# Cross attention and a routed feed-forward block on eight cores: four engine orders changed around the end of the attention

## The chip, the cores and the metric

The kernel runs on all 8 cores of one Trainium2 chip, each core on one of the 8 sequences of the batch, with no exchange between them. The metric is the device time in microseconds of the slowest core, as the median of several runs. Engines: PE (TensorE, products and transposes), ACT (ScalarE), DVE (VectorE), POOL (GpSimd) and SP (SyncE, which only issues DMAs here).

## The reference

For each sequence of 256 tokens and 128 features:

```
x = x + attention(layernorm(x), ctx)       # 16 heads of width 8, softmax over 256 keys, w_o, b_o
h = layernorm(x)
scores = sigmoid(h @ router.T)             # 16 experts
sc = scores + e_bias
group score = sum of the best two sc in each of 4 groups; keep the best 2 groups
keep the best 4 experts of them; weights = scores / sum(scores) * 2.5
routed = sum over experts of weight * (silu(h @ gate.T) * (h @ up.T)) @ down.T   # width 64 each
shared = (silu(h @ sh_gate.T) * (h @ sh_up.T)) @ sh_down.T                        # width 128
x = x + routed + shared
```

All 16 experts are computed for every token; those that are not chosen get weight zero.

## The kernel before

The 256 tokens are two tiles of 128 (`t` = 0, 1). The kernel is written as one list of calls for each engine (from line 600 on for PE, behind the helpers for the others), and each list is the order in which that engine works; semaphores alone tie the engines together. An engine that waits at one call holds everything behind it.

**Attention.** It runs over 16 units `u`, each two heads' rows of a tile; units 0 to 7 are tile 0, units 8 to 15 tile 1. `scores(q)` fills four PSUM banks with the scores of four units. DVE's `maxima(u)` adds the mask, negates and writes `sco` to SBUF with the row maxima `mx`. For most units POOL's `shift(u)` takes the maximum off; for units 0, 4, 8, 12 and 15 ACT's `early_exps(u)` does shift and exponential at once. PE's `turn(u)` transposes the unit (L476) into one of two banks, ACT's `keep_prob(u)` moves it to SBUF, with the exponential where that is still to be done. `turn(u)` waits for `keep_prob(u-2)`, since it writes the same bank. `weigh(q)` (L497) multiplies four units with the values, once the last `keep_prob` of the four is done; `keep_o(q)` copies the result; `turn_o(q)` transposes it back into the bank `ps_c`, `over_sums(q)` on DVE divides by the sums, `turn_back(t)`, `keep_o_t(t)` and `project_o(t)` apply w_o, and `residual(t)` (L959) adds x and the bias that POOL's `add_bias` has prepared.

**Second norm.** `variance2` in three steps, `centre2`, POOL's `rsqrt2(t)` (a power, L321), `half_rstd`, PE's `turn_x(t)`, ACT's `keep_x2(t)` (rounded part) and DVE's `low_x2(t)` (the rest). The norm's factor is applied to the products, not to x.

**Feed-forward.** Its 10 stages `i` are five parts for each tile: part 0 is the shared expert and the router, parts 1 to 4 hold four experts each. `gate_up(i)` is three products (high x high, low x high, high x low, L554 to L558); the weights are split into `gate_up_high` by ACT's `high_weights(p)` and `gate_up_low` by POOL's `low_weights(p)`. Then `silu(i)` on ACT, `hidden(i)` on DVE (gate times up), `weigh_hidden(i)` on DVE or POOL (times the routing weight; stage 9 has `weigh_up` and `gated_up` on DVE in their place), `turn_hidden(i)` on PE, `keep_hidden(i)` on ACT (stage 5 on DVE), `project_down(i)` on PE. `gate_up(i)` from stage 4 on writes a bank that `hidden(i-3)` or an earlier one must have read. `tanh(t)` on ACT reads the router's part of stages 0 and 5; `routing(t, step)` has 13 steps on DVE, ten of which are needed for the weights `e_w`, the last three for the factor `e_rec` of `result(t)`. Each step waits for the one before it. `silu_table` is a call of ACT that loads the table with silu, ahead of the first `silu`; tanh is in that table and in the one before.

**Order around the change.** PE did `turn(14)`, `turn(15)`, `gate_up(0)`, `turn_o(2)`, both halves of `weigh(3)`, `gate_up(1)`, `turn_o(3)`, `gate_up(2)`, `turn_back(1)`, `gate_up(3)`, `turn_hidden(0)`, `project_o(1)`, `turn_hidden(1)`. DVE did the first eight norm and routing calls of tile 0, with `over_sums(2)` and `over_sums(3)` among the routing steps, and `residual(1)` and its statistics after the last of them.

Of the kernel before, what the change touches and what calls it, by code (L numbers as in the profile page):

```python
# [129 lines left out]
def build(nc, x, bias, front, w_q, mask, middle, w_gate_up, w_down, out):  # L130
# [5 lines left out]
    with es:  # L136
# [153 lines left out]
        def _(pool):  # L290
# [60 lines left out]
            half_bias()  # L351
            add_bias()
            shift(1)
            shift(2)
            low_weights(0)
            shift(3)
            shift(5)
            shift(6)
            shift(7)
            shift(9)  # L360
            shift(10)
            low_weights(1)
            shift(11)
            shift(13)
            low_weights(2)
            shift(14)
            rsqrt2(0)
            low_weights(3)
            low_weights(4)
            weigh_hidden(2)  # L370
            rsqrt2(1)
# [5 lines left out]
        def _(pe):  # L377
# [225 lines left out]
            turn_xn(0)  # L603
            turn_xn(1)
            project_k(1)
# [40 lines left out]
            gate_up(0)  # L646
            turn_o(2)
            weigh(3, range(EARLY))
            weigh(3, range(EARLY, PER_QUAD))
            gate_up(1)  # L650
            turn_o(3)
            gate_up(2)
            turn_back(1)
            gate_up(3)
            turn_hidden(0)
            project_o(1)
            turn_hidden(1)
            project_down(0)
            gate_up(4)
            turn_x(1)  # L660
            turn_hidden(2)
            project_down(1)
            gate_up(5)
            gate_up(6)
            turn_hidden(3)
            turn_hidden(4)
            project_down(2)
            gate_up(7)
            gate_up(8)
            turn_hidden(5)  # L670
            project_down(3)
            gate_up(9)
            turn_hidden(6)
            project_down(5)
            turn_hidden(7)
            project_down(4)
            turn_hidden(8)
            project_down(6)
            turn_hidden(9)
# [5 lines left out]
        def _(act):  # L685
# [96 lines left out]
            lay_wk(0)  # L782
            lay_wk(1)
            lay_wq(0)
            lay_wq(1)
            high_of_k(0)
            keep_xn(1)
            high_of_q(0)
            high_of_k(1)
# [5 lines left out]
            high_of_q(3)  # L795
            high_weights(1)
            keep_prob(0)
            values()
# [12 lines left out]
            high_weights(3)  # L811
# [17 lines left out]
            silu(0)
# [415 lines left out]
```

How the kernel before makes its waits and increments, by code:

```python
        @block.sync  # L275
        def _(sp):
            sp.dma_start(x_in[:].rearrange("p t d -> p (t d)"), x).then_inc(x_loaded, 16)
            sp.dma_start(wq_in[:], w_q).then_inc(wq_loaded, 16)
            sp.dma_start(mask_in[:], mask).then_inc(mask_loaded, 16)
            sp.dma_start(mid_sb[:], middle).then_inc(mid_loaded, 16)
            for n, cols in enumerate(GATE_UP_HALVES):
                sp.dma_start(gate_up_t[:, cols], w_gate_up[:, cols]).then_inc(gate_up_loaded[n], 16)
            sp.dma_start(down_t[:].rearrange("p c d -> p (c d)"), w_down).then_inc(down_loaded, 16)
            for t in range(TT):
                sp.wait_ge(y_ready, t + 1)
                sp.dma_start(out[:, t, :], y_sb[:, t, :]).then_inc(stored, 16)
            sp.wait_ge(stored, 16 * TT)
# [1 line left out]
        @block.gpsimd  # L289
        def _(pool):
            nc.gpsimd.memset(zeros[:], 0.0).then_inc(zeros_ready, 1)
            nc.gpsimd.memset(ident[:], 0.0).then_inc(pool_const, 1)
            pool.wait_ge(pool_const, 1)
            nc.gpsimd.affine_select(out=ident[:], in_=ident[:], compare_op=ALU.not_equal, fill=1.0, base=0,
                                    pattern=[[-1, P]], channel_multiplier=1).then_inc(ident_ready, 1)
            nc.gpsimd.memset(neg_half[:], -0.5).then_inc(pool_const, 1)
# [4 lines left out]
            nc.gpsimd.memset(bias_scale[0:2 * GROUPS], scale).then_inc(bias_const, 1)  # L301
            nc.gpsimd.memset(v_ext[:], 0.0).then_inc(pool_const, 1)
            pool.wait_ge(pool_const, 3)
```

## Time and profile before

| | |
|---|---|
| median of 3 runs | 48.45 us (48.37 to 48.55) |
| the profiled execution | 48.37 us, of which the span from first to last instruction is 46.6 us on the slowest core |
| spans of the cores | 45.9 to 46.6 us |
| granted TensorE clock | 1.000 on all cores |
| busy share of the span | PE 89%, PEld 70%, DVE 70%, ACT 70%, POOL 52% |

Times in the rows are microseconds from the start of the span, on the slowest core. An instruction's duration is longer than the distance to the next one on its engine, since the end of one overlaps the start of the next; a row with "x2" covers both. Because the shares are averages over stages with different limits, the stages have to be read one by one.

### The profile page before, as it was taken

How to read it: one execution, taken by the hardware profiler on the slowest of the kernel's cores; microseconds unless marked ns; L12 is line 12 of the kernel's file. 1: busy time of each engine (PE TensorE's matmuls, PEld its weight loads, DVE VectorE, ACT ScalarE, POOL GpSimd, SP SyncE). 2: the span in 40 equal slices, each digit the busy share in tenths (PEclk: the TensorE clock that was granted, in tenths of full speed). 3: DMA queues.
4: the chain of work that ended last, by engine and by line, in shares of the span. 5: the costliest groups of instructions: out<-in, count | busy, mean ns of one | idle time of the engine just before them, and what ended most of it. 6: DMA issues, size and time to landing. Idle time of an engine off the chain costs nothing.

```text
span 46.6 us, 1171 instructions; the slowest of 8 cores (45.9 to 46.6 us)
## 1 busy us (share of the span) xinstructions
PE 41.7 (89%) x381; PEld 32.7 (70%) x381; DVE 32.4 (70%) x170; ACT 32.5 (70%) x78; POOL 24.4 (52%) x38
## 2 busy tenths in 40 slices
PE   2999979999999799999998999998899999999800
PEld 1334549776959578878768798874589888899700
DVE  1403954799979959979971821899998999994020
ACT  0561944908998999999879989999457648385000
POOL 3940410700799999799999795003939000560000
PEclk9999999999999999999999999999999999999999
DMA  0087679998930000000000000000000000000102
GB/s 0 0 282 193 45 170 245 237 249 329 380 135 16 0 14 0 0 0 0 0 0 0 14 0 0 7 0 0 0 0 0 14 0 0 0 0 0 56 0 63
DMA packets 1478, 2.85 MB, mean 61 GB/s; under 512 B 176, under 2 KB 960, under 8 KB 1472
## 3 DMA queue, kind: packets, MB, share of 16 engines
q1 hardware_dynamic: 1296, 2.57, 19.9%
q10 hardware_dynamic: 176, 0.20, 1.2%
q8 instruction: 3, 0.05, 0.5%
q14 instruction: 3, 0.02, 0.2%
HBM read 2.65 MB, written 0.13 MB: 60 GB/s over the span
## 4 chain that ended last, share of the span: by engine, by line
PE 52%; DVE 14%; POOL 10%; ACT 8%; DMA 8%; issue 3%; DVEq 0%
PE ps_e L476 13%; DMA x_in<-x 8%; POOL sco L315 7%; PE ps_o L497 7%; PE ps_e L575 5%; DVE sco L920 5%; PE ps_c L593 4%; PE ps_o L593 4%; PE ps_s L554 3%; PE ps_s L558 3%; PE ps_s L555 3%; ACT L773 3%; PE ps_s L457 2%; ACT prob L723 2%; POOL rstd L309 2%
## 5 line engine op out<-in xcount | busy, mean ns | idle before, releaser
L315 POOL TENSOR_TENSOR sco<-sco,mx 128x512 f32<-128x512 f32 x11 | 11.2, 1037 | 3.0 <-DVE mx L920 3.0
L476 PE MATMUL ps_e<-ident,sco 128*128 128x128 f32 x64 | 9.1, 278 | 0.6 <-POOL sco L315 0.3
L476 PEld LDWEIGHTS ps_e<-ident,sco 128*128 128x128 f32 x64 | 6.9, 141 | 1.9 <-issue 0.9
L340 POOL TENSOR_TENSOR gate_up_low<-gate_up_t,gate_up_high 128x512 fp32r<-128x512 f32 (+1 forms) x5 | 5.9, 1182 | 3.6 <-ACT gate_up_high L747 3.6
L723 ACT ACTIVATE prob<-ps_e 128x512 f32<-128x512 f32 x11 | 6.3, 595 | 0.4 <-PE ps_e L476 0.3
L920 DVE CUSTOM_DVE_ANT_0 sco<-ps_s,mid_sb 128x256 f32<-128x256 f32 x16 | 5.8, 419 | 0.8 <-PE ps_s L457 0.8
L920 DVE CUSTOM_DVE_ANT_0 sco<-ps_s,mask_in 128x256 f32<-128x256 f32 x16 | 5.7, 420 | 0.3 <-PE ps_s L457 0.3
L760 ACT ACTIVATE g_act<-ps_s,rstd 128x256 f32<-128x256 f32 (+1 forms) x10 | 4.5, 454 | 1.8 <-PE ps_s L558 1.7
L382 PE MATMUL ps_s<-zeros 128*128 128x512 bf16 (+1 forms) x12 | 4.4, 561 | 0.9 <-POOL zeros L291 0.9
L348 POOL TENSOR_TENSOR hid_w<-hid,e_w 128x256 f32<-128x256 f32 x4 | 2.8, 721 | 4.0 <-DVE e_w L1033 3.9
L497 PE MATMUL ps_o<-prob,v_ext 128*32 128x128 f32 x128 | 4.8, 276 | 0.0
L713 ACT ACTIVATE sco<-sco,mx 128x256 f32<-128x256 f32 x10 | 4.5, 504 | 0.1
L554 PE MATMUL ps_s<-gate_up_high,x_high 128*128 128x512 f32 (+2 forms) x11 | 4.6, 416 | 0.0
L779 ACT COPY hid_t<-ps_e 128x256 f32<-128x256 f32 (+1 forms) x9 | 3.2, 360 | 1.8 <-PE ps_e L575 1.7
L497 PEld LDWEIGHTS ps_o<-prob,v_ext 128*32 128x32 f32 x128 | 3.7, 109 | 0.6 <-issue 0.3
L558 PE MATMUL ps_s<-gate_up_high,x_low 128*128 128x512 f32 (+2 forms) x11 | 3.9, 356 | 0.0
L382 PEld LDWEIGHTS ps_s<-zeros 128*128 128x128 bf16 x12 | 1.6, 144 | 3.2 <-issue 2.2
L555 PE MATMUL ps_s<-gate_up_low,x_high 128*128 128x512 f32 (+2 forms) x11 | 3.9, 353 | 0.0
L575 PE MATMUL ps_e<-ident,hid_w 128*128 128x128 f32 x16 | 3.0, 281 | 0.2 <-DVE hid_w L1079 0.2
L721 ACT COPY prob<-ps_e 128x512 f32<-128x512 f32 x5 | 2.9, 586 | 0.2 <-PE ps_e L476 0.2
L1055 DVE TENSOR_TENSOR hid<-g_act,ps_s 128x256 f32<-128x256 f32 x7 | 2.8, 414 | 0.1
L747 ACT CAST gate_up_high<-gate_up_t 128x512 fp32r<-128x512 f32 (+1 forms) x5 | 2.9, 571 | 0.0
(132 smaller groups left out, 90.6 us busy)
## 6 DMA issues: line engine op xcount, KB each, us to landing
gate_up_t<-w_gate_up SPq DMA_DIRECT2D x1, 768.0 KB, 10.6
down_t<-w_down SPq DMA_DIRECT2D x1, 576.0 KB, 11.5
gate_up_t<-w_gate_up SPq DMA_DIRECT2D x1, 392.0 KB, 8.7
mid_sb<-middle SPq DMA_DIRECT2D x1, 328.5 KB, 6.1
front_sb<-front ACTq DMA_DIRECT2D x1, 192.0 KB, 3.7
x_in<-x SPq DMA_DIRECT2D x1, 128.0 KB, 3.5
mask_in<-mask SPq DMA_DIRECT2D x1, 128.0 KB, 3.4
out<-y_sb SPq DMA_DIRECT2D x2, 64.0 KB, 1.6
```

The lines of the kernel that those rows point to most:

```text
L315: nc.gpsimd.tensor_tensor(sco[:, u, at], sco[:, u, at], mx[:, u, at].unsqueeze(2).to_broadcast([P, len(heads), S]), ALU.subtract).then_inc ...
L340: nc.gpsimd.tensor_tensor(gate_up_low[:, cols], gate_up_t[:, cols], gate_up_high[:, cols].bitcast(f32), ALU.subtract).then_inc(weights_low, 1)
L382: nc.tensor.matmul(bank[:, 0:cols], zeros[:].to_broadcast([P, P]), zeros[:].to_broadcast([P, cols]), start=True, stop=True)
L476: last = nc.tensor.transpose(ps_e[u % 2][:, at:at + P], sco[:, u, n, k * P:(k + 1) * P], ident[:])
L497: last = nc.tensor.matmul(ps_o[r * ROWS:(r + 1) * ROWS, n * P:(n + 1) * P], v_ext[:, k, h, :], prob[:, u, n, k, :], start=(k == 0), stop=( ...
L554: nc.tensor.matmul(out, x2_high[:, t, :], gate_up_high[:, cols], start=True, stop=False)
L555: nc.tensor.matmul(out, x2_high[:, t, :], gate_up_low[:, cols], start=False, stop=False)
L558: last = nc.tensor.matmul(out, x2_low[:, t, :], gate_up_high[:, cols], start=False, stop=True)
L575: last = nc.tensor.transpose(turn_banks[i % 2][:, m * P:(m + 1) * P], src[:, t, c * P:(c + 1) * P], ident[:])
L713: last = nc.scalar.activation(sco[:, u, n, :], sco[:, u, n, :], ACT.Exp, bias=mx[:, u, n:n + 1], scale=-1.0)
L723: last = nc.scalar.activation(prob[:, u, early:2].rearrange("p n k s -> p (n k s)"), ps_e[u % 2][:, early * S:2 * S], ACT.Exp, scale=-1.0)
L920: nc.vector.tensor_tensor_reduce(out=sco[:, u, n, :], in0=ps_s[u % PER_QUAD][:, n * S:(n + 1) * S], in1=mask_of[tile_of(u)], scale=-1.0, s ...
```

## The change

It moves calls within the lists of PE, ACT, DVE and POOL; no call is added, removed or altered, and SP's list of DMAs stays.

- PE: `project_k(1)` between the two transposes of the input. `gate_up(0)` behind `weigh(3)`. `turn_o(3)` ahead of `gate_up(1)`, `turn_back(1)` ahead of `gate_up(2)`, `project_o(1)` ahead of `gate_up(3)`. `turn_hidden(1)` and `(2)` behind `gate_up(6)`. Later stages in another order.
- ACT: the weights are laid out in another order. `values` ahead of `keep_prob(0)`. `high_weights(3)` and `(4)` behind `keep_prob(4)` and `(5)`; `early_exps(8)` behind `keep_prob(7)`. `tanh(0)` behind the table load and `silu(0)`. `keep_o_t(1)` ahead of `silu(1)`, `keep_x2(1)` ahead of `silu(3)`, `keep_hidden(1)` behind `silu(5)`.
- DVE: `over_sums(2)` and `(3)` ahead of the first routing step of tile 0; `residual(1)`, the statistics, `centre2(1)`, `hidden(1)`, `hidden(2)` and `low_x2(1)` among the routing steps of tile 0; the last three routing steps of tile 0 near the end.
- POOL: `half_bias` and `add_bias` among the shifts, `low_weights(0)` behind `shift(6)`, `(1)` behind `shift(13)`, `(2)` behind `rsqrt2(0)`; `rsqrt2(1)` ahead of `weigh_hidden(2)`.

POOL:

```diff
-            half_bias()
-            add_bias()
             shift(1)
             shift(2)
-            low_weights(0)
             shift(3)
             shift(5)
             shift(6)
+            low_weights(0)
             shift(7)
             shift(9)
+            half_bias()
             shift(10)
-            low_weights(1)
             shift(11)
             shift(13)
-            low_weights(2)
+            low_weights(1)
+            add_bias()
             shift(14)
             rsqrt2(0)
+            low_weights(2)
             low_weights(3)
             low_weights(4)
+            rsqrt2(1)
             weigh_hidden(2)
-            rsqrt2(1)
             weigh_hidden(3)
```

PE:

```diff
             turn_xn(0)
+            project_k(1)
             turn_xn(1)
-            project_k(1)
...
             turn(15)
-            gate_up(0)
             turn_o(2)
             weigh(3, range(EARLY))
             weigh(3, range(EARLY, PER_QUAD))
+            gate_up(0)
+            turn_o(3)
             gate_up(1)
-            turn_o(3)
+            turn_back(1)
             gate_up(2)
-            turn_back(1)
+            project_o(1)
+            turn_hidden(0)
             gate_up(3)
-            turn_hidden(0)
-            project_o(1)
-            turn_hidden(1)
             project_down(0)
+            turn_x(1)
             gate_up(4)
-            turn_x(1)
-            turn_hidden(2)
-            project_down(1)
             gate_up(5)
             gate_up(6)
+            turn_hidden(1)
+            turn_hidden(2)
+            gate_up(7)
             turn_hidden(3)
+            project_down(1)
+            gate_up(8)
             turn_hidden(4)
             project_down(2)
-            gate_up(7)
-            gate_up(8)
             turn_hidden(5)
+            gate_up(9)
             project_down(3)
-            gate_up(9)
             turn_hidden(6)
+            turn_hidden(7)
             project_down(5)
-            turn_hidden(7)
             project_down(4)
             turn_hidden(8)
+            turn_hidden(9)
             project_down(6)
-            turn_hidden(9)
             project_down(7)
```

ACT:

```diff
             lay_wk(0)
+            lay_wq(0)
+            high_of_k(0)
+            lay_wq(1)
+            high_of_k(1)
+            high_of_q(0)
             lay_wk(1)
-            lay_wq(0)
-            lay_wq(1)
-            high_of_k(0)
             keep_xn(1)
-            high_of_q(0)
-            high_of_k(1)
             high_of_q(1)
...
             keep_prob(4)
+            high_weights(3)
             keep_prob(5)
-            early_exps(8)
+            high_weights(4)
             keep_o(0)
             keep_prob(6)
             keep_prob(7)
-            high_weights(3)
+            early_exps(8)
             early_exps(12)
...
             keep_prob(15)
-            tanh(0)
             silu_table()
             keep_o(3)
             silu(0)
+            tanh(0)
+            keep_o_t(1)
             silu(1)
-            high_weights(4)
             silu(2)
-            keep_o_t(1)
             keep_hidden(0)
-            keep_hidden(1)
+            keep_x2(1)
             silu(3)
-            keep_x2(1)
             silu(4)
-            keep_hidden(2)
             tanh(1)
             silu(5)
+            keep_hidden(1)
             silu(6)
+            keep_hidden(2)
+            silu(7)
             keep_hidden(3)
-            silu(7)
             keep_hidden(4)
```

DVE:

```diff
             low_x2(0)
+            over_sums(2)
             half_rstd(0)
+            over_sums(3)
             routing(0, 0)
             routing(0, 1)
             routing(0, 2)
-            over_sums(2)
+            hidden(0)
             routing(0, 3)
             routing(0, 4)
+            residual(1)
             routing(0, 5)
+            variance2(1, 0)
             routing(0, 6)
-            hidden(0)
+            variance2(1, 1)
             routing(0, 7)
+            centre2(1)
+            hidden(1)
+            variance2(1, 2)
+            hidden(2)
             routing(0, 8)
-            over_sums(3)
+            low_x2(1)
             routing(0, 9)
-            routing(0, 10)
-            hidden(1)
-            hidden(2)
+            half_rstd(1)
+            add_shared(0)
             weigh_hidden(1)
-            residual(1)
-            variance2(1, 0)
-            variance2(1, 1)
-            centre2(1)
-            variance2(1, 2)
-            add_shared(0)
             hidden(3)
-            low_x2(1)
+            routing(1, 0)
             hidden(4)
-            half_rstd(1)
+            routing(1, 1)
+            hidden(5)
+            routing(1, 2)
+            hidden(6)
             weigh_hidden(4)
...
             routing(1, 8)
-            hidden(7)
+            routing(0, 10)
             routing(1, 9)
+            weigh_hidden(6)
             keep_hidden(5)
-            weigh_hidden(6)
             hidden(8)
+            routing(1, 10)
             weigh_up(9)
-            add_shared(1)
-            routing(1, 10)
             gated_up(9)
             routing(1, 11)
+            add_shared(1)
+            routing(0, 11)
+            routing(0, 12)
             result(0)
```

## Rows read from the trace of the kernel before

**Rows 1.** The profiled core in the view of spans and granted clocks.

```profile
core 3: 46.6 us, clock 1.000
```

**Rows 2.** Busy us of each engine by stretch: PE, PEld, DVE, ACT, POOL; clock; DMA.

```profile
15.00:20.00 5.00, 4.70 (x67) 3.75 (x65) 4.48 (x26) 5.00 (x12) 4.71 (x6) 1.00 0.01 3
...
30.00:32.00 2.00, 1.99 (x12) 1.22 (x8) 1.83 (x13) 1.88 (x6) 0.00 (x0) 1.00 0.00 0
32.00:34.00 2.00, 1.58 (x9) 1.21 (x10) 1.93 (x9) 1.14 (x4) 1.83 (x2) 1.00 0.00 0
34.00:37.00 3.00, 3.00 (x22) 2.65 (x21) 2.71 (x12) 2.11 (x7) 1.36 (x3) 1.00 0.03 5
```

**Rows 3.** Chain that ended last: start us, us, engine, tile or line.

```profile
28.97 1.27 ACT L773
...
33.12 0.63 DVE hid_w L1079
...
33.79 0.44 PE ps_e L575 x2
...
42.75 1.35 PE ps_c L593 x12
```

**Rows 4.** Timeline of ACT, front: start us, us, engine, line, operation, tiles.

```profile
8.19 0.47 ACT L696 ACTIVATE k_high<-ps_e,low_k 128x256 fp32r<-128x256 f32 x1
8.55 0.37 ACT L701 ACTIVATE q_high<-ps_o,low_q 128x128 fp32r<-128x128 f32 x1
```

**Rows 5.** Timeline of POOL, up to 19 us.

```profile
8.53 0.64 POOL L329 TENSOR_TENSOR x_bias<-x_in,mid_sb 128x256 f32<-128x256 f32 x1
...
13.91 0.78 POOL L340 TENSOR_TENSOR gate_up_low<-gate_up_t,gate_up_high 128x272 fp32r<-128x272 f32 x1
14.65 4.03 POOL L315 TENSOR_TENSOR sco<-sco,mx 128x512 f32<-128x512 f32 x4
```

**Rows 6.** Timeline of ACT, 15 to 20 us.

```profile
15.00 1.06 ACT L723 ACTIVATE prob<-ps_e 128x512 f32<-128x512 f32 x2
...
16.92 0.61 ACT L747 CAST gate_up_high<-gate_up_t 128x512 fp32r<-128x512 f32 x1
17.43 0.59 ACT L721 COPY prob<-ps_e 128x512 f32<-128x512 f32 x1
...
18.41 0.91 ACT L713 ACTIVATE sco<-sco,mx 128x256 f32<-128x256 f32 x2
```

**Rows 7.** Timeline of PE: `weigh(1)`.

```profile
20.74 1.08 PE L497 MATMUL ps_o<-prob,v_ext 128*32 128x128 f32 x32
```

**Rows 8.** Timeline of DVE: `residual(0)`.

```profile
25.47 0.29 DVE L959 TENSOR_TENSOR x<-ps_c,x_bias 128x128 f32<-128x128 f32 x1 [1.22 <-PE ps_c L525]
```

**Rows 9.** Timeline of ACT around the table load.

```profile
28.19 0.58 ACT L721 COPY prob<-ps_e 128x512 f32<-128x512 f32 x1
...
30.37 0.35 ACT L729 COPY o_raw<-ps_o 128x256 f32<-128x256 f32 x1
```

**Rows 10.** Timeline of PE: `weigh(3)`, and `turn_hidden(8)` near the end.

```profile
28.63 1.54 PE L497 MATMUL ps_o<-prob,v_ext 128*32 128x128 f32 x32
...
41.70 0.38 PE L575 MATMUL ps_e<-ident,hid_w 128*128 128x128 f32 x2
```

**Rows 11.** Timeline of DVE from the first routing step on.

```profile
28.98 0.17 DVE L1000 TENSOR_SCALAR sig<-r_tanh 128x16 f32<-128x16 f32 x1 [1.02 <-ACT r_tanh L753]
...
33.03 0.70 DVE L1079 TENSOR_TENSOR hid_w<-hid,e_w 128x256 f32<-128x256 f32 x1
33.66 0.28 DVE L959 TENSOR_TENSOR x<-ps_c,x_bias 128x128 f32<-128x128 f32 x1
...
36.42 0.42 DVE L1079 TENSOR_TENSOR hid_w<-hid,e_w 128x256 f32<-128x256 f32 x1
...
39.75 0.17 DVE L1033 SCALAR_TENSOR_TENSOR e_w<-e_rep,sig_rstd 128x16 f32<-128x16 f32 x1
```

**Rows 12.** Timeline of POOL: `low_weights(4)`, and what it waited for.

```profile
32.17 1.28 POOL L340 TENSOR_TENSOR gate_up_low<-gate_up_t,gate_up_high 128x512 fp32r<-128x512 f32 x1 [3.57 <-ACT gate_up_high L747]
```

More of the change, by code:

```diff
@@ L795, in _ @@
             high_of_q(3)
+            values()
+            keep_prob(0)
             high_weights(1)
-            keep_prob(0)
-            values()
             early_exps(4)
@@ L818, in _ @@
             keep_prob(11)
+            early_exps(15)
             keep_prob(12)
-            early_exps(15)
             keep_prob(13)
+            keep_x2(0)
             keep_o(2)
-            keep_x2(0)
             keep_prob(14)
             keep_prob(15)
-            tanh(0)
             silu_table()
@@ L1125, in _ @@
             maxima(12)
+            over_sums(0)
             maxima(13)
-            over_sums(0)
             maxima(14)
@@ L1140, in _ @@
             routing(0, 2)
-            over_sums(2)
+            hidden(0)
             routing(0, 3)
             routing(0, 4)
+            residual(1)
             routing(0, 5)
+            variance2(1, 0)
             routing(0, 6)
-            hidden(0)
+            variance2(1, 1)
             routing(0, 7)
+            centre2(1)
+            hidden(1)
+            variance2(1, 2)
+            hidden(2)
             routing(0, 8)
-            over_sums(3)
+            low_x2(1)
             routing(0, 9)
-            routing(0, 10)
-            hidden(1)
-            hidden(2)
+            half_rstd(1)
+            add_shared(0)
             weigh_hidden(1)
-            residual(1)
-            variance2(1, 0)
-            variance2(1, 1)
-            centre2(1)
-            variance2(1, 2)
-            add_shared(0)
             hidden(3)
-            low_x2(1)
+            routing(1, 0)
             hidden(4)
-            half_rstd(1)
+            routing(1, 1)
+            hidden(5)
+            routing(1, 2)
+            hidden(6)
             weigh_hidden(4)
-            routing(1, 0)
-            routing(1, 1)
-            routing(1, 2)
-            hidden(5)
             routing(1, 3)
             routing(1, 4)
-            routing(0, 11)
             routing(1, 5)
             routing(1, 6)
-            hidden(6)
+            hidden(7)
             routing(1, 7)
-            routing(0, 12)
             routing(1, 8)
-            hidden(7)
+            routing(0, 10)
             routing(1, 9)
+            weigh_hidden(6)
             keep_hidden(5)
-            weigh_hidden(6)
             hidden(8)
+            routing(1, 10)
             weigh_up(9)
-            add_shared(1)
-            routing(1, 10)
             gated_up(9)
             routing(1, 11)
+            add_shared(1)
+            routing(0, 11)
+            routing(0, 12)
             result(0)
```

## The prediction

> **What bounds the kernel now.** I read the spans of the cores first, then the busy times by stage, the chain of waits, and last the timelines of the four engines around each edit. The profiled core is the slowest of the eight, 46.6 us at a granted clock of 1.000 [rows 1]. By stage the reader is to see three regimes. From 15 to 20 us ACT and POOL are full (5.00 and 4.71 of 5 us) [rows 2]: the attention is paced by them. From 30 to 34 us DVE is nearly full (1.83 and 1.93 of 2 us) and PE pauses (1.58 of 2 us at the end) [rows 2]. From 34 us on PE is full (3.00 of 3) and DVE at 2.71 of 3 [rows 2]. The chain of waits says where one regime turns into the next: the table load (28.97, 1.27 us), then `keep_o(3)` and `silu(0)`, DVE's routing, `weigh_hidden(1)` (33.12, 0.63 us), `turn_hidden(1)` on PE at 33.79, and from there PE alone down to the last product, 42.75 + 1.35 = 44.10 [rows 3]. So the end is: when `turn_hidden(1)` starts, plus 10.31 us of PE.
>
> **The front (PE, ACT).** `project_k(1)` between the two transposes fills a wait of PE, about 0.1 us. On ACT the 128x256 copy of `lay_wk(1)` and `keep_xn(1)` move behind `high_of_q(0)`. Before, `high_of_k(1)` stood there with a pitch of 0.36 us [rows 4]; the two that replace it take about 0.35 and 0.2. So `high_of_q(1)` starts at about 8.6 where it started at 8.55, and DVE, whose packing and maxima follow it without a gap, starts them when it did. I count 0, bounds -0.1 and +0.1.
>
> **The middle (POOL, ACT).** `low_weights(0)` (0.78 us) leaves its place ahead of `shift(3)` [rows 5], which then ends 0.73 us sooner; but `turn(3)` also waits for the buffer that `keep_prob(1)` empties, 15.00 + 0.58 [rows 6], so it starts at about 15.64, 0.1 sooner. `shift(5)` then waits for DVE's maxima at 15.2, and POOL is back in its old rhythm by `shift(7)` (17.99, where it was at 14.65 + 3 x 1.02 = 17.71 [rows 5]). On ACT `high_weights(3)` and `(4)` now stand ahead of `keep_prob(6)` and `(7)`, while `early_exps(8)`, two activations with a pitch of 0.40 each [rows 6], moves behind them. Two casts at a pitch of 0.49 to 0.51 [rows 6] less that pair of 0.8 is +0.2 us; with the 0.1 gained and the 0.04 by which `keep_o(0)` follows more tightly, `keep_prob(7)` ends at about 20.7. `weigh(1)` on PE started at 20.74 [rows 7] and starts at 20.73. PE reaches it some 0.4 us sooner (`scores(3)` comes earlier) and waits. From here on the rest of the middle repeats the old times within 0.06 us. `half_bias` and `add_bias` (0.64) [rows 5] go behind POOL's shifts: by my sum `add_bias` ends at 25.2, and `residual(0)` starts at 25.47, waiting for PE [rows 8]. The cover is 0.3 us; if POOL were later by more than that, everything behind the residual would be. Swapping `early_exps(15)` with `keep_prob(12)`, and `keep_o(2)` with `keep_x2(0)`, moves `keep_prob(15)` by less than 0.05 us. The middle: 0, bounds -0.3 (the gain of 0.4 at `weigh(0)` survives in part) and +0.2.
>
> **Around the table load.** Before, ACT did `keep_prob(15)` (28.19 + 0.58 = 28.77), `tanh(0)`, the load (28.97), `keep_o(3)` (30.37) [rows 3, 9]. With `tanh` behind the load, the load starts at 28.83 and `keep_o(3)` at 28.83 + 1.40 = 30.23, a gain of 0.14. PE now does `weigh(3)` before `gate_up(0)`: `weigh(3)` had taken 1.54 us instead of 1.08 since its second half waited for `keep_prob(15)` [rows 7, 10]; that wait stays, `gate_up(0)` follows at 29.37 to 29.78, and then PE's queue stands at `turn_o(3)`, which needs `keep_o(3)`'s end, 30.58. That is a new pause of 0.88 us; in the old order `gate_up(1)` stood ahead of `turn_o(3)` and filled it. `turn_o(3)` ends at 31.04, and DVE has `over_sums(3)` **ahead of the first routing step**. So the routing of tile 0 starts at 31.46, where it started at 28.98 [rows 11]. That is the price of the change: 2.1 us in which DVE has almost nothing to do.
>
> **What DVE does from there.** From the first routing step of tile 0 to the last that tile 1's weights need (28.98 to 39.75) [rows 11] DVE took 10.77 us. Of that, `over_sums(2)` (0.38) is now done in the idle time, and routing steps 11 and 12 of tile 0 (0.12 each) come later: 10.15 us are left. Begun with `over_sums(3)` at 31.08 they would end at 41.23, 1.48 late: the upper bound. But the new order packs better. In the old one `residual(1)` and its statistics stood one behind another, each waiting for the last: `residual(1)` at 33.66 [rows 11] and `add_shared(0)` 1.1 later with only four others between, with instructions whose pitch without such a wait is about 0.2; put between routing steps, they save 0.4. The routing steps themselves follow each other at 0.2 to 0.35 when dependent and at 0.08 to 0.12 when something else stands between: another 0.3 over the two tiles. Two stalls of 0.2 around `low_x2(1)` go (the transposes now come earlier relative to DVE): 0.4. Together 1.1, so tile 1's weights start at about 40.15; without any loss in `weigh_hidden(1)`, next, it would be 39.87, the lower bound.
>
> **One shared path.** `weigh_hidden(1)` on DVE took 0.70 us at 33.03, `weigh_hidden(4)`, the same shape, 0.42 at 36.42 [rows 11]; during the first, POOL was in `low_weights(4)` (32.17 to 33.45), [rows 12], during the second it had no instruction running. In the new order POOL's low weights are over by 31.0, but `rsqrt2(1)` now stands ahead of POOL's `weigh_hidden(2)`, and this starts the moment the weights are there, at 35.35, and DVE's `weigh_hidden(1)` at 35.64, in the middle of it. I take the 0.70 again. The Trainium skill, GPSIMD Engine Reference, Key points, says that GpSimd shares its SBUF interfaces with VectorE and contends with DVE instructions that have two SBUF inputs. The row at 33.03 agrees with it. By that rule the sum is 0.28 above what it would be by the 0.42 row alone. PE stands ready for `turn_hidden(1)` from 36.06 (after `gate_up(6)`); it starts at 36.1 or 36.4.
>
> **The end.** From the start of tile 1's last weight step it goes: that step and the wait on it, POOL's and DVE's weighing, `keep_hidden(5)`, `hidden(8)` 0.78 later; 0.42 for it; POOL's `weigh_hidden(8)` 0.71; the transposes of stage 8 and then 2.39 us of PE as before (41.70 to 44.09) [rows 10]; waits of 0.05 between. In all 4.40. 40.15 + 4.40 = 44.55 against 44.09: **+0.46 us**. PE's own path gives 44.17 or 44.42: it is no longer the bound, though close. Behind the last product nothing changes. That `project_down(6)` now stands behind stage 9's transposes costs nothing: both are wanted before the last three products. The profiled execution took 48.37 us, 46.6 us span and 1.8 around it; 48.37 + 0.46 = 48.83. The median of the three runs is 48.45, 0.08 above; I forecast 48.8.
>
> **The rivals.**
> - *The order is as good as the old one.* DVE packs to the lower bound (39.87) and `weigh_hidden(1)` meets no contention, or the middle keeps 0.2 us of its gain: 44.27 or a little less, +0.18 or less: 48.3 to 48.65. For it: 1.1 us of packing is worked out from pitches, and rows with 0.08 us between independent steps exist. Against it: DVE was busy for 2.71 of 3 us there already [rows 2].
> - *PE is the bound and gains (the other side).* The total work of PE does not change; what it has left once `turn_o(3)` starts is about 12.6 us. If DVE kept up, PE would have only the pause for `turn_x(1)` (0.5): 30.66 + 12.6 + 0.5 + 0.16 = 43.9, -0.17, and -0.67 without that pause: 47.7 to 48.2. It decides at the start of tile 1's last weight step: before 39.5 us PE gains, after 39.7 it doesn't. For it: the new order removes PE's pauses at 32.0 and 33.5, and stage 7 and later have more slack. Against it: DVE starts its chain 2.1 us late.
> - *No packing.* The dependent steps wait as they did; weights at 41.23, the end near 45.6, +1.5: 49.9; half of the packing, 49.3. For it: each wait between engines that my sum sets at 0.05 can be 0.1.
> - *The early high weights bring nothing by themselves.* `gate_up(4)` at 34.26 would have found them at the old time also. That is inside all of these.
>
> **How the numbers follow.** Forecast case (48.65 to 49.1) 0.42; as good as before 0.25; PE gains 0.20; little packing (49.1 and above) 0.13. The range: 48.0 leaves out about half of PE's gain, 49.4 half of the last case. This kernel's measurement can tell about 0.5% (0.24 us) from no change. Faster by over 0.5% (under 48.21) 0.20, within 0.25, slower (over 48.69) 0.55.
>
> **What would show it.** The load at about 28.8; a pause of PE of 0.9 us before `turn_o(3)`; `sig` of tile 0 at 31.4 to 31.5; `weigh_hidden(1)` at 35.6 with 0.6 to 0.7 us; `e_w` of tile 1 near 40.1; PE waiting for POOL's stage 7 and 8 at the end. `weigh(1)` at 20.7 shows the middle right; a start at 20.4 shows a gain that I set at nothing. If `residual(0)` waits for POOL, the cover of `add_bias` was too thin. If `e_w` of tile 1 starts before 39.5, my sum of DVE is wrong.

## The result, and the profile after

The kernel with the change took 49.3 us (median of four runs, 48.99 to 49.62) where the kernel before took 48.5 in the same series: a ratio of 1.017, with an interval of 1.013 to 1.020. It is slower, by 0.8 us. Here and below a median is over all executions of a kernel, and a ratio over those in the faster of the two states into which executions fall. The profiled execution took 49.25 us, of which 47.5 are the span of the slowest core, core 1.

```profile
core 1: 47.5 us, clock 1.000
```

The windows by stage, in the columns of [rows 2]:

```profile
15.00:20.00 5.00, 4.71 (x67) 3.69 (x66) 4.49 (x26) 5.00 (x12) 4.68 (x6) 1.00 0.01 3
30.00:32.00 2.00, 1.86 (x12) 1.29 (x11) 0.67 (x5) 1.21 (x5) 1.32 (x2) 1.00 0.00 0
32.00:34.00 2.00, 2.00 (x12) 1.46 (x11) 1.93 (x16) 1.34 (x4) 0.00 (x0) 1.00 0.00 0
34.00:37.00 3.00, 2.77 (x16) 2.05 (x15) 3.00 (x17) 1.57 (x6) 1.28 (x3) 1.00 0.00 0
```

The attention looks as before. From 30 to 32 us DVE went from 1.83 to 0.67 busy, and from 34 to 37 it is full (3.00, was 2.71) while PE, full before, has pauses (2.77). In these two stretches DVE and PE have changed places. The chain that ended last:

```profile
28.98 1.17 ACT L773
...
31.27 0.22 DVE den L948
31.65 0.17 DVE sig L1000
...
34.32 0.33 PE ps_c L529
...
43.08 1.89 PE ps_c L593 x16
```

In the kernel before, the chain came to DVE with `hidden(0)`, and the first routing steps, which follow `tanh(0)` from 28.98 on, were not on it:

```profile
31.03 0.35 DVE hid L1051
```

Now it comes to DVE with `over_sums(3)` and runs through the first routing steps and the statistics of tile 1 to `turn_x(1)` on PE (34.32). From there on it names PE alone, as it did before from 33.79 on. The end of the chain carries 16 products in one group, where it had 12 [rows 3]. DVE's timeline, in order of time: `residual(0)`, `over_sums(3)`, the first routing step, `residual(1)`, the weights of tile 0, `weigh_hidden(1)`, one step of tile 1, the weights of tile 1, `add_shared(1)`:

```profile
25.73 0.29 DVE L959 TENSOR_TENSOR x<-ps_c,x_bias 128x128 f32<-128x128 f32 x1 [1.30 <-POOL x_bias L329]
...
31.27 0.21 DVE L948 RECIPROCAL den<-ps_c 128x8 f32<-128x8 f32 x1 [2.12 <-PE ps_c L515]
...
31.65 0.17 DVE L1000 TENSOR_SCALAR sig<-r_tanh 128x16 f32<-128x16 f32 x1
...
33.10 0.29 DVE L959 TENSOR_TENSOR x<-ps_c,x_bias 128x128 f32<-128x128 f32 x1
...
35.26 0.16 DVE L1033 SCALAR_TENSOR_TENSOR e_w<-e_rep,sig_rstd 128x16 f32<-128x16 f32 x1
...
35.61 0.86 DVE L1079 TENSOR_TENSOR hid_w<-hid,e_w 128x256 f32<-128x256 f32 x1
...
37.22 0.30 DVE L1005 TENSOR_TENSOR pair_max<-sc 128x8 f32<-128x8 f32 x1
...
40.30 0.17 DVE L1033 SCALAR_TENSOR_TENSOR e_w<-e_rep,sig_rstd 128x16 f32<-128x16 f32 x1
...
42.51 0.27 DVE L1091 TENSOR_TENSOR x_shared<-ps_c,x 128x128 f32<-128x128 f32 x1
```

PE's timeline, with `weigh(1)`, `weigh(3)`, `turn_o(3)`, and the tail:

```profile
20.92 1.08 PE L497 MATMUL ps_o<-prob,v_ext 128*32 128x128 f32 x32
...
28.51 1.57 PE L497 MATMUL ps_o<-prob,v_ext 128*32 128x128 f32 x32
30.01 0.39 PE L554 MATMUL ps_s<-gate_up_high,x_high 128*128 128x272 f32 x1
...
30.79 0.44 PE L515 MATMUL ps_c<-ident,o_raw 128*128 128x128 f32 x2
...
41.06 0.91 PE L575 MATMUL ps_e<-ident,hid_w 128*128 128x128 f32 x4
...
42.48 0.60 PE L575 MATMUL ps_e<-ident,hid_w 128*128 128x128 f32 x4
...
42.93 2.02 PE L593 MATMUL ps_c<-down_t,hid_t 128*128 128x128 f32 x16
```

And POOL's, with `add_bias`, `low_weights(2)` to `(4)`, `weigh_hidden(2)`, `(7)` and `(8)`:

```profile
24.98 0.64 POOL L329 TENSOR_TENSOR x_bias<-x_in,mid_sb 128x256 f32<-128x256 f32 x1
...
27.57 3.75 POOL L340 TENSOR_TENSOR gate_up_low<-gate_up_t,gate_up_high 128x512 fp32r<-128x512 f32 x3
...
35.57 0.61 POOL L348 TENSOR_TENSOR hid_w<-hid,e_w 128x256 f32<-128x256 f32 x1 [0.28 <-DVE e_w L1033]
...
40.62 1.61 POOL L348 TENSOR_TENSOR hid_w<-hid,e_w 128x256 f32<-128x256 f32 x2 [3.13 <-DVE e_w L1033]
```

The last product ends at 42.93 + 2.02 = 44.95, where it ended at 44.10: 0.85 us later. Of this, 0.11 us is the input, which came later in this profile (next section).

### The profile page after: what moved, and what is told of

Read it like the earlier page. It is cut to its first block, busy times and chain, and to the rows that moved or that the text cites. A ratio compares the mean times of both kernels' runs of the same rounds, so it can differ in the third digit from the quotient of the medians.

```text
span 47.5 us, 1171 instructions; the slowest of 8 cores (46.6 to 47.5 us)
## 1 busy us (share of the span) xinstructions
PE 42.4 (89%) x381; PEld 32.4 (68%) x381; DVE 32.0 (67%) x170; ACT 32.0 (67%) x78; POOL 24.3 (51%) x38
## 4 chain that ended last, share of the span: by engine, by line
PE 59%; ACT 13%; DVE 9%; DMA 8%; issue 3%; POOL 2%; DVEq 0%
PE ps_e L476 13%; DMA x_in<-x 8%; PE ps_o L497 7%; PE ps_e L575 5%; PE ps_c L593 4%; PE ps_o L593 4%; ACT prob L723 3%; PE ps_e L393 3%; PE ps_s L554 3%; PE ps_s L558 3%; PE ps_s L555 3%; PE ps_c L419 3%; ACT L773 2%; PE ps_s L442 2%; ACT prob L721 2%
## 5 line engine op out<-in xcount | busy, mean ns | idle before, releaser
L696 ACT ACTIVATE k_high<-ps_e,low_k 128x256 fp32r<-128x256 f32 (+1 forms) x3 | 1.6, 547 | 2.6 <-PE ps_e L396 2.6
L321 POOL TENSOR_TENSOR rstd<-var,neg_half 128x1 f32<-128x1 f32 x2 | 1.1, 560 | 3.8 <-DVE var L971 3.8
```

## The experiments

Cores and profiles differ in when x arrives: in the kernel before `turn_xn` starts at 5.97 to 6.57 us, by core. That is no part of the change. So beside the time I give for each kernel a **distance**: from the first transpose of the input (`turn_xn`, 6.57 before and 6.68 after) to the start of the last `y_sb` on DVE (44.24 and 45.10), as the median of the cores whose clock was 1.000. Within one kernel these cores agree to about 0.2 us, mostly 0.1. The last `y_sb` is `result(1)`. The next columns count from `turn_xn` too: the first routing step of tile 0 (`sig`), the weights `e_w` of tile 0 and of tile 1. The last column is the distance less `e_w` of tile 1, the tail. In the table and the text, before and after name the kernels without and with the change. Each ratio is against the kernel before as it ran in the same series, with a median between 48.3 and 48.5.

| kernel | median us | ratio to before (95%) | distance | first step | e_w 0 | e_w 1 | tail |
|---|---|---|---|---|---|---|---|
| before | 48.5 | | 37.66 | 22.41 | 25.46 | 33.17 | 4.49 |
| after | 49.3 | 1.017 (1.013 to 1.020) | 38.39 | 24.95 | 28.55 | 33.59 | 4.80 |
| late_new | 49.15 | 1.016 (1.012 to 1.021) | 38.50 | 25.05 | 28.66 | 33.70 | 4.80 |
| front_new | 51.07 | 1.032 (1.025 to 1.038) | 39.28 | 22.46 | 27.21 | 34.78 | 4.50 |
| front_new_short | 50.31 | 1.028 (1.020 to 1.035) | 37.60 | 22.47 | 25.52 | 33.11 | 4.49 |
| hw4_early | 49.29 | 1.019 (1.013 to 1.024) | 38.59 | 22.81 | 26.51 | 34.09 | 4.50 |
| fill_pause | 49.51 | 1.023 (1.019 to 1.027) | 38.75 | 25.30 | 28.91 | 33.95 | 4.80 |
| route_first | 51.56 | none | 40.41 | 23.14 | 26.94 | 35.60 | 4.81 |
| route_first_short | 52.28 | 1.064 (1.057 to 1.072) | 39.67 | 23.14 | 26.22 | 34.87 | 4.80 |
| no_overlap | 49.09 | 1.015 (1.009 to 1.021) | 38.30 | 24.95 | 28.55 | 33.50 | 4.80 |
| tail_old | 49.31 | 1.020 (1.012 to 1.028) | 38.63 | 24.96 | 28.57 | 33.61 | 5.02 |
| mended | 49.28 | 1.020 (1.013 to 1.028) | 38.52 | 24.95 | 28.55 | 33.50 | 5.02 |
| pool_short | 53.11 | none | 38.06 | 24.95 | 28.55 | 33.27 | 4.79 |
| before_short4 | 48.73 | 1.008 (1.003 to 1.013) | 37.50 | 22.38 | 25.43 | 33.01 | 4.49 |

The tail is 4.49 or 4.50 us in every kernel with the old late orders, and 4.79 to 4.81 in all with the new ones but `tail_old` and `mended`, wherever the weights of tile 1 come.

In the profiles of `front_new`, `front_new_short` and `pool_short` two cores each had a mean granted clock of 0.961 to 0.966 and a longer span, and so had core 7 in `route_first`. The distances leave these cores out, the times do not. In `front_new` that hides a part of the price: on its cores 5 and 7 the clock was 0.50 from 34 to 37 us, behind a stretch (30 to 34 us) in which PE was busy for 2.1 and 2.3 us of 4, and their distance is 40.7; on core 0, with 2.3 of 4 as well, it stayed at 1.00. In `front_new_short` and `pool_short` the clock fell between 6 and 12 us, where `xn` was late (last section).

### Which half carries the loss

`late_new` has the front and middle of before and the late orders of after, with `high_weights(4)` right behind `high_weights(3)`. Against after, on ACT and POOL in the middle:

```diff
             keep_prob(4)
-            high_weights(3)
             keep_prob(5)
-            high_weights(4)
+            early_exps(8)
             keep_o(0)
             keep_prob(6)
             keep_prob(7)
-            early_exps(8)
+            high_weights(3)
+            high_weights(4)
```

> The old orders up to the second norm of tile 0, except that high_weights(4) stands behind high_weights(3), and the changed orders from there on. Theory A: the whole loss is here, +0.6 to +0.9 against the kernel before, 49.1 to 49.4; sig of tile 0 starts 2.3 to 2.6 us later than before and e_w of tile 1 0.4 to 0.6 later. Rival B (front): within 0.2 of the kernel before, 48.3 to 48.7.

1.016 and a distance of 38.50, where after has 1.017 and 38.39. So the **late orders** are enough to make the loss, and beside them the new front gives at best 0.1 us. (The new front here includes `over_sums(0)` ahead of `maxima(13)` on DVE, which the change makes too.) `front_new` is the other half: all new orders up to the second norm of tile 0, and the late ones of before.

```diff
             shift(13)
-            low_weights(2)
+            low_weights(1)
+            add_bias()
             shift(14)
             rsqrt2(0)
+            low_weights(2)
             low_weights(3)
             low_weights(4)
             weigh_hidden(2)
```

> The changed orders up to the second norm of tile 0 (input, projections, attention units, with all high weights early on ScalarE), and the old orders from there on. Theory A (the loss is made behind the table load, where VectorE's routing of tile 0 starts 2.4 us late): this kernel is no slower than the one before, within 0.15 us of it, and since low_weights(4) is then over before weigh_hidden(1) starts (0.42 us in place of 0.70), up to 0.3 us faster: 48.1 to 48.5. Rival B (the loss is made in the front: ScalarE's early casts hold back the attention, and add_bias on GpSimd holds back residual(0)): +0.5 to +0.8, 49.0 to 49.3.

It is slower than after: distance 39.28, 1.62 more than before, and neither of the two cases expected it. The halves do not add up: 0.84 for the late orders by themselves, 1.62 for the front by itself, and 0.73 for both together. Its timeline from `low_weights` on, all engines, on core 3:

```profile
27.33 3.79 POOL L340 TENSOR_TENSOR gate_up_low<-gate_up_t,gate_up_high 128x512 fp32r<-128x512 f32 x3
...
28.93 0.97 DVE L1000 TENSOR_SCALAR sig<-r_tanh 128x16 f32<-128x16 f32 x1 [1.08 <-ACT r_tanh L753]
...
30.01 1.14 DVE L1005 TENSOR_TENSOR pair_max<-sc 128x8 f32<-128x8 f32 x1
```

The first step comes on time (22.46), but an instruction on 16 columns takes 0.97 us instead of 0.17, and one on 8 columns 1.14. Both end where POOL's do: three of 3.79 / 3 = 1.26 us from 27.33 end near 28.6, 29.9 and 31.1, and DVE's at 29.90 and 31.15. In the kernel before POOL was idle there, since `low_weights(4)` waited for ACT till 32.17 [rows 12].

### Is it the collision with POOL?

`hw4_early` is the kernel before with one call moved, so that POOL finds `gate_up_high` ready early:

```diff
             keep_prob(5)
+            high_weights(4)
             early_exps(8)
...
             silu(1)
-            high_weights(4)
             silu(2)
```

> The kernel before with one edit: high_weights(4) stands behind keep_prob(5) on ScalarE, as in the changed kernel, all else in the old order; low_weights(4) then follows low_weights(3) on GpSimd, at 28.6 to 29.8. Theory D (small VectorE instructions of the routing wait for a whole instruction of GpSimd when both want the shared path, as sig with 0.97 and pair_max with 1.14 us did in the kernel with the old late orders): sig or pair_max of tile 0 takes 0.8 to 1.1 us, and the end comes 0.4 to 0.9 later, less 0.28 since weigh_hidden(1) then meets nothing: 48.7 to 49.2. Rival E (earlier weights only help): weigh_hidden(1) takes 0.42, 48.0 to 48.2.

```profile
27.71 2.52 POOL L340 TENSOR_TENSOR gate_up_low<-gate_up_t,gate_up_high 128x512 fp32r<-128x512 f32 x2
...
29.38 0.89 DVE L1000 TENSOR_SCALAR sig<-r_tanh 128x16 f32<-128x16 f32 x1 [1.02 <-ACT r_tanh L753]
30.18 0.16 DVE L1001 SCALAR_TENSOR_TENSOR sc<-r_tanh,be_half 128x16 f32<-128x16 f32 x1
```

One moved call costs 1.9%, as much as the whole change: 0.40 us because the cast stands in the full middle of ACT (first step 22.81 for 22.41), and 0.72 because `sig` starts during POOL's second instruction and ends with it (27.71 + 2.52 = 30.23). So `e_w` of tile 0 comes 1.05 later. `weigh_hidden(1)`, which now meets no `low_weights` (0.42 for 0.70), gives some back, and 0.93 is left at the end. `front_new_short` then shortens what collides. `low_weights(2)` to `(4)` compute 16 of their columns, and the rest of `gate_up_low` is zero, so that part of the low half of the weights is left out:

```diff
+            nc.gpsimd.memset(gate_up_low[:, first:].bitcast(f32), 0.0).then_inc(pool_const, 1)
...
                 cols = gate_up_of(p)
+                if p in SHORT:
+                    cols = slice(cols.start, cols.start + 16)
```

> The kernel with the new orders up to the second norm of tile 0 and the old ones behind it, with low_weights(2), (3) and (4) cut to their first 16 columns (the low part of the other weights is zero, set once at the start). Theory D (the 3.2% of that kernel were collisions of GpSimd's low weights with VectorE's routing, and nothing in the front): sig and pair_max back at 0.17 us, and the time 48.0 to 48.5, as before the change or a little less. Rival B (the front costs by itself): 49.0 or above.

```profile
28.17 0.58 POOL L347 TENSOR_TENSOR gate_up_low<-gate_up_t,gate_up_high 128x16 fp32r<-128x16 f32 x3
...
29.76 0.17 DVE L1007 TENSOR_SCALAR sig<-r_tanh 128x16 f32<-128x16 f32 x1 [1.07 <-ACT r_tanh L760]
...
30.05 0.17 DVE L1012 TENSOR_TENSOR pair_max<-sc 128x8 f32<-128x8 f32 x1
```

`sig` and `pair_max` are back at 0.17, and the distance is 37.60, that of before. So the collision made about all of `front_new`'s 1.62 us; against `before_short4` (37.50, next) the new front by itself is worth 0.1 us at most. The time does not show it, 50.31 where 48.0 to 48.5 was expected: the memset at the head collides too (last section), so that `turn_xn` starts at 6.99 as the median of the cores, for 6.09 before, and the clock fell on some cores. `before_short4` makes the same cut for `low_weights(4)` alone, in the kernel before:

```diff
+            SHORT = (4,)
```

> The kernel before with low_weights(4) alone cut to its first 16 columns (the low part of the rest is zero). weigh_hidden(1) then meets nothing: 0.42 us in place of 0.70, TensorE's turn_hidden(1) 0.28 sooner, and as TensorE runs without a pause from there, the end 0.25 to 0.3 sooner: 48.0 to 48.1 against 48.3. If the 0.70 did not come from GpSimd, no change.

`weigh_hidden(1)` fell from 0.70 to 0.42 us and the distance from 37.66 to 37.50: of 0.28 us, 0.16 arrived. The time itself rose by 0.8%, since the memset moved `turn_xn` back (6.53 for 6.09).

### Is it the pause of PE, or where the routing starts?

`fill_pause` puts one product back into the pause ahead of `turn_o(3)`:

```diff
             gate_up(0)
-            turn_o(3)
             gate_up(1)
+            turn_o(3)
```

> The changed kernel with gate_up(1) ahead of turn_o(3), as before the change, so that TensorE's pause there is filled. Theory A (VectorE's chain): turn_o(3) and over_sums(3) come about 0.3 us later, the routing with them, and the end is the same or up to 0.3 us later: 49.3 to 49.6. Rival C (TensorE's pause is what was lost): the end comes 0.3 to 0.5 us sooner, 48.8 to 49.0.

It is 0.36 us worse than after. PE starts `turn_o(3)` at 31.05 behind the product, DVE's `over_sums(3)` at 31.46, and every later step keeps that lag, up to `e_w` of tile 1 (33.95 for 33.59). Filling this pause of PE moves the end back: what counts here is when `over_sums(3)` comes. `route_first` starts that chain early again: `gate_up(0)` and `tanh(0)` ahead of the table load, nine routing steps ahead of `over_sums(3)`, `residual(1)` and `weigh_hidden(1)` behind them.

```diff
             keep_prob(15)
+            tanh(0)
             silu_table()
...
             half_rstd(0)
-            over_sums(3)
             routing(0, 0)
...
             routing(0, 8)
+            over_sums(3)
             routing(0, 9)
             hidden(1)
+            residual(1)
```

> The changed kernel, with tanh(0) ahead of the table load again, gate_up(0) ahead of turn_o(2) again, and on VectorE the routing steps 0 to 8 of tile 0 ahead of over_sums(3), with residual(1) and its statistics behind step 9. Theory A (VectorE's late start sets the end): sig of tile 0 is back near 29, e_w of tile 0 near 32.5, and the end comes 0.5 to 0.8 us sooner than in the changed kernel: 48.5 to 48.8. Rival C (TensorE sets the end: its new pause ahead of turn_o(3) and the order of its last products): the pause stays, and so does the time, 49.1 to 49.4.

Distance 40.41, where 0.5 to 0.8 us less than after was expected. The windows of its slowest core, core 7, and what ACT waited for:

```profile
28.00:33.00 5.00, 2.71 (x39) 1.94 (x38) 4.16 (x23) 2.47 (x6) 2.55 (x3) 1.00 0.00 2
33.00:37.00 4.00, 4.00 (x14) 3.41 (x15) 2.13 (x10) 1.48 (x4) 0.28 (x1) 0.58 0.00 0
```

```profile
33.51 0.37 ACT L738 ACTIVATE o_t<-ps_c,mid_sb 128x128 f32<-128x128 f32 x1 [2.40 <-PE ps_c L521]
```

`over_sums(3)` came at 32.48, so `turn_back(1)` waited, behind it all products from `gate_up(2)` on, and on ACT `keep_o_t(1)`, with `silu(1)` and all later ones behind it. PE was busy for 2.71 of 5 us, and then on core 7 the granted clock was 0.58 on average over four microseconds, for most of them at the lower of its two levels (1.2 GHz); that core's distance is 41.15. On core 0 PE was busy for the same 2.71 us, and the clock stayed at 1.00 from 33 to 37 us. The 40.41 comes from such cores, so the lower clock is no part of it. `route_first_short`, with the same cut of `low_weights(2)` to `(4)` as above, takes the collisions out:

```diff
+            SHORT = (2, 3, 4)
```

> The kernel with the changed late orders and the routing of tile 0 ahead of over_sums(3), with low_weights(2), (3) and (4) cut to their first 16 columns (low part of the rest zero). Theory D: without collisions sig and pair_max take 0.17 us, and the time falls from 51.6 by at least 1.5 us. If the order itself were at fault (turn_back(1) waits for over_sums(3), with gate_up(2) and ScalarE's silu(1) behind it), 50.5 or above.

Distance 39.67: the collisions were 0.74 us of it. It is still 1.3 us worse than after, as the second case of the expectation has it. The late order needs `over_sums(3)` early; the routing cannot simply go ahead of it.

### What the last terms are worth

`no_overlap` holds POOL's `weigh_hidden(2)` back until DVE's `weigh_hidden(1)` is done:

```diff
                 pool.wait_ge(route_step[t], WEIGHT_STEPS)
+                if i == 2:
+                    pool.wait_ge(hid_weighted[1], 1)
```

> The changed kernel, with one more wait: GpSimd's weigh_hidden(2) starts only when VectorE's weigh_hidden(1) is done, so that the two do not run side by side. Theory A with the shared path: weigh_hidden(1) takes 0.42 us in place of 0.86, e_w of tile 1 comes 0.4 us sooner, and the end 0.3 to 0.45 sooner: 48.8 to 49.0. Rival (the 0.86 has another cause, or TensorE sets the end by then): the length or the end stays, 49.1 to 49.4, since weigh_hidden(2) is 0.4 us later.

```profile
35.55 0.42 DVE L1081 TENSOR_TENSOR hid_w<-hid,e_w 128x256 f32<-128x256 f32 x1
...
36.14 1.20 POOL L350 TENSOR_TENSOR hid_w<-hid,e_w 128x256 f32<-128x256 f32 x2 [0.91 <-DVE hid_w L1081]
36.21 0.57 DVE L1002 TENSOR_SCALAR sig<-r_tanh 128x16 f32<-128x16 f32 x1
```

The 0.44 us went from `weigh_hidden(1)`, and `sig` of tile 1 took 0.57 instead of 0.16: the collision moved on to the next instruction, and 0.09 us was left. `pool_short` cuts POOL's weighing to 4 of each 64 columns, so most of stages 2, 3, 7 and 8 is left out of the routed sum (a memset at the head sets it to zero):

```diff
-                nc.gpsimd.tensor_tensor(by_expert(hid_w, t, p), by_expert(hid, t, p), weights_of(t, p), ALU.mult)\
+                nc.gpsimd.tensor_tensor(by_expert(hid_w, t, p)[:, :, 0:4], by_expert(hid, t, p)[:, :, 0:4],
+                                        weights_of(t, p)[:, :, 0:4], ALU.mult)\
```

> The changed kernel with GpSimd's four weigh_hidden cut to 4 of the 64 columns of each expert (the other columns of stages 2, 3, 7 and 8 are set to zero once at the start and enter the sum as zero). It takes the shared path and GpSimd's share of the end away. Theory (VectorE's chain with its collisions sets the end): weigh_hidden(1) 0.42 us, pair_max of tile 1 0.17 in place of 0.30, e_w of tile 1 0.5 us sooner, the end 0.5 to 0.8 us sooner, 48.2 to 48.6, where TensorE takes over. If the late start of the routing weighed by itself, 48.8 or above.

`weigh_hidden(1)` 0.45, `e_w` of tile 1 0.32 us sooner, distance 38.06: 0.33 less than after. That is all that POOL's weighing costs. The time, 53.11 where 48.2 to 48.6 was expected, does not show it, as `turn_xn` starts at 7.66 (6.09 before) and the clock fell on some cores. From `turn_x(1)` on PE now has no pause for 7.70 us:

```profile
34.90:42.60 7.70, 7.70 (x54) 6.96 (x55) 7.22 (x41) 5.08 (x15) 1.66 (x5) 1.00 0.01 2
```

So here it is PE that sets the pace from `turn_x(1)` on, and the kernel still ends 0.40 us behind the one before. And the tail is as long as ever (4.79). Its end, on core 1:

```profile
42.82 0.20 PEld L579 LDWEIGHTS ps_e<-ident,hid_w 128*128 128x128 f32 x2 [0.16 <-DVE hid_w L1075]
...
43.17 2.02 PE L597 MATMUL ps_c<-down_t,hid_t 128*128 128x128 f32 x16
```

PE now waits for `gated_up(9)` ahead of `turn_hidden(9)`, and all 16 products of the last four `project_down` stand behind it. The first of them, `project_down(6)`, waits for `add_shared(1)` too, which the new order of DVE has behind `gated_up(9)`. In all kernels with the new late orders this product starts 0.42 us after `add_shared(1)` does (here 42.75 and 43.17, in the changed kernel 42.51 and 42.93); in the kernel before it was 0.71:

```profile
41.21 0.29 DVE L1091 TENSOR_TENSOR x_shared<-ps_c,x 128x128 f32<-128x128 f32 x1
```

`tail_old` puts the old order of PE back:

```diff
             turn_hidden(6)
-            turn_hidden(7)
             project_down(5)
+            turn_hidden(7)
             project_down(4)
             turn_hidden(8)
-            turn_hidden(9)
             project_down(6)
+            turn_hidden(9)
```

> The changed kernel with the order of TensorE's last products as before: project_down(5) between turn_hidden(6) and (7), project_down(6) between turn_hidden(8) and (9). Theory (the wait for GpSimd's weigh_hidden(7), 0.3 us at 41.2, is now not covered): 0.2 us sooner, 49.0 to 49.1. Rival (weigh_hidden(8) is the next late one, so nothing is gained): 49.2 to 49.3.

```profile
42.90 0.68 PE L593 MATMUL ps_c<-down_t,hid_t 128*128 128x128 f32 x4 [0.21 <-DVE x_shared L1091]
43.42 0.38 PE L575 MATMUL ps_e<-ident,hid_w 128*128 128x128 f32 x2
```

It is worse, 5.02, where 0.2 us less than after was expected: `project_down(6)` writes the bank that `add_shared(1)` has to read first (42.48 to 42.75 here), so it starts when it did, and the transposes of stage 9 now follow it (0.22 us). PE's tail and DVE's belong together. `mended` joins `no_overlap`, `tail_old` and the early place of `half_bias` and `add_bias`:

```diff
+            half_bias()
+            add_bias()
             shift(1)
...
-            add_bias()
             shift(14)
```

> The changed kernel with three edits together: the wait that keeps weigh_hidden(2) off weigh_hidden(1), the old order of TensorE's last products, and add_bias and half_bias at the head of GpSimd's list again. If the three add up, 0.3 to 0.45 and 0.2 and 0.1: 48.5 to 48.7; what is then left above the kernel before (48.3 in the last call) is the late start of the routing. If VectorE's late start alone is the cause, 49.0 or above.

The distance, 38.52, is what `no_overlap` (-0.09) and `tail_old` (+0.24) give together, 38.54. The bias's early place gives nothing more, and the 48.5 to 48.7 that was expected is missed. No kernel here that leaves nothing out beats the one before. Not tried: `project_down(6)` ahead of `turn_hidden(9)` together with `add_shared(1)` ahead of `gated_up(9)`.

## Why the prediction came out as it did

The forecast was +0.46 us at the last product, 48.8; measured are +0.85 there and 49.3. The sign and the place of the loss hold, two terms were too small, and the end was read wrongly. The 49.3 is inside the range, but it lies where the prediction had put "little packing" (49.1 and above, 0.13), and not in the forecast case (48.65 to 49.1); and the packing was there.

- **The front.** `turn_xn` started 0.11 later in this profile. `late_new` and `front_new_short` show that the new front is worth at most 0.1 us either way. Right.
- **The middle.** `weigh(1)` at 20.92 is 20.74 + 0.11 + 0.07: right, no gain survived. The cover of `add_bias` missed: set at 0.3 us with an end at 25.2, it ended at 24.98 + 0.64 = 25.62, and `residual(0)` waited for POOL. It came at 25.73, 0.15 late beyond the head's 0.11. `mended` shows that nothing behind it hung on that.
- **Around the table load.** Load 28.98 for 28.83, first step 31.65 for 31.46: late by the 0.1 to 0.2 inherited. The pause of PE was **mis-sized**: 0.88 us was forecast, but `weigh(3)` ended when it did before, `gate_up(0)` started at 30.01 and not at 29.37, and about 0.14 us was left. The row that the prediction read gave it already: 28.63 + 1.54 = 30.17 as the end of `weigh(3)`. It did not matter, as `turn_o(3)` waits for `keep_o(3)` anyway.
- **What DVE does from there.** 31.46 to 40.15 was forecast, 8.69 us; 31.65 to 40.30 is 8.65. The 1.1 us of packing were there in sum, even with `weigh_hidden(1)` at 0.86; whether its three parts are as large as the prediction made them was not measured.
- **One shared path.** Forecast 0.70 at 35.64, measured 0.86 at 35.61: the place right, the size too small. The price of the collision is no fixed ratio: DVE's instruction ends 0.29 us after POOL's (35.57 + 0.61 = 36.18, and 35.61 + 0.86 = 36.47), and in the kernel before it ended 0.28 after POOL's (33.45 and 33.73) [rows 11, 12].
- **PE's own path** was given as 44.17 or 44.42, no longer the bound. In the changed kernel PE pauses only twice from `turn_x(1)` on, ahead of `turn_hidden(1)` (36.52) and of `turn_hidden(7)` (41.53). `pool_short` takes both pauses away and still ends 0.40 behind the kernel before (38.06 and 37.66), where 44.17 and 44.42 against 44.09 are +0.08 and +0.33. So PE's path was set too short, and what POOL's weighing holds back adds 0.33 to it.
- **The end** is the step that failed. 4.40 us was forecast from `e_w` of tile 1, measured 44.95 - 40.30 = 4.65; to `y_sb` the table says 4.80 for 4.49. I wrote that `project_down(6)` behind stage 9's transposes costs nothing, and gave no price to `turn_hidden(7)` ahead of `project_down(5)` on PE, nor to `add_shared(1)` behind `gated_up(9)` on DVE. The timeline of the kernel before, DVE's `gated_up(9)` and PE behind it:

```profile
41.54 0.42 DVE L1071 TENSOR_TENSOR hid_w<-g_act,hid 128x256 f32<-128x256 f32 x1
...
41.92 0.61 PE L593 MATMUL ps_c<-down_t,hid_t 128*128 128x128 f32 x4
...
42.37 0.38 PE L575 MATMUL ps_e<-ident,hid_w 128*128 128x128 f32 x2
...
42.59 1.50 PE L593 MATMUL ps_c<-down_t,hid_t 128*128 128x128 f32 x12
```

  While `gated_up(9)` ended, PE did the four products of `project_down(6)`, and 12 followed the last transposes, 2.84 us after `e_w`. Now 16 follow, 2.63 after `e_w`: 0.21 sooner, and 2.02 - 1.50 = 0.52 longer, which is the 0.31 of the tail. Two holders come in together there. The first is POOL's `weigh_hidden(7)`: PE waits for it ahead of `turn_hidden(7)` (41.53), while `project_down(5)`, two products of 0.11 us each, which in the old order filled that wait, comes behind it; from there to the last product PE has no pause of note. The second is `gated_up(9)` with `add_shared(1)`, 0.42 us after whose start `project_down(6)` starts. `no_overlap` and `pool_short`, in which the first wait is shorter or gone, have the same tail, so the second is enough by itself. That a kernel without either would have the old tail is not shown.

Together: 0.46 forecast, 0.15 for the weights of tile 1 (40.30 for 40.15) and 0.25 for the end give 0.86, for 0.85 measured. Of the 0.15, 0.11 is the input that came later and no part of the change. Of the rivals, "as good as the old" and "PE gains" fall: the last weight step came at 40.30, well behind the 39.7 from which PE can't gain. "No packing" falls as well. The price of the change begins where it was named first, with DVE's chain that starts 2.5 us later behind `over_sums(3)`: `late_new` and `fill_pause` show that. No kernel here has the late orders with an early chain and nothing else amiss, so how much of the loss the late start makes is not shown. What was not foreseen is why the old place can't be had with the weights early: the collision with POOL stands there (`front_new`, `hw4_early`).

## What to carry to other kernels

Before a wait is taken away, ask which engine then becomes busy, and beside what: one cast moved forward (`hw4_early`) cost 1.9%, the larger part of it since another engine then ran into a chain of dependent small steps. Where one engine pauses just ahead of what the late chain waits for, the pause may be worth keeping: a product put into it (`fill_pause`) moved the chain and the end back by 0.36 us. And the order of the tail is one order over all engines: count the products that stand behind the last arriving input, and see which bank each of them needs and which engine has to read it first.

## What the runs showed of the hardware

**A small DVE instruction can wait for a whole one of POOL.** `sig` on 16 columns took 0.17 us alone and 0.97, 0.89 and 0.57 beside POOL; `pair_max` on 8 columns 0.17 and 1.14. An instruction with one of its inputs in PSUM (`hid`, 0.41 at 36.88 in the changed kernel, beside POOL's `weigh_hidden(3)`) or with one column (`rstd_half`, 0.14 at 29.00, beside `low_weights`) did not wait. It goes the other way also: POOL's two weighings took 1.20 in a row when it started first (`no_overlap`) and 1.61 where DVE's had started at 40.58, 0.04 before it. The Trainium skill, SBUF — State Buffer, SBUF: two separate sides, says that the ports shared by VectorE and GpSimd are an exclusive lock between a GpSimd instruction and a VectorE one that has two SBUF inputs or runs in a 2-port mode: whichever starts first holds them for the whole instruction, and the other blocks. The trace agrees in the main: `sig` in `hw4_early` ends at 30.27, POOL's instruction at 30.23. The hold seems to end a little before POOL's recorded end: `sig`, 0.17 us long, ends 0.04 us behind it, `weigh_hidden(1)`, 0.42 us long, 0.29 us behind it, so both go on about 0.13 us ahead of it; and `gated_up(9)` in the changed kernel, which starts at 42.10, 0.13 us ahead of the end of POOL's `weigh_hidden(8)`, takes its plain 0.42. My prediction took the price from one earlier collision; by these rows it is the rest of POOL's instruction less some 0.13 us, here 0.13 us (`pair_max` 0.30 for 0.17, at 37.22) to 0.97 (`pair_max` 1.14).

**A memset does it as well.** On core 1 of `pool_short`, a memset of POOL and the two `xn` that the whole kernel waits for (0.58 to 0.61 us for both where POOL was idle):

```profile
5.04 2.02 POOL L332 MEMSET hid_w<- 128x2304 f32 x1
...
5.13 2.08 DVE L893 TENSOR_SCALAR xn<-x_in,mv,rstd 128x128 f32<-128x128 f32 x2 [0.24 <-POOL rstd L309]
```

That is why the four kernels with a memset at the head are compared by distance.
